# Set-up waits for inputs only, a gate's correction moves to its stage's end, and the first queries' clip goes to VectorE

**Profiler page.** One profiled execution on the slowest core, in us unless ns is written; L12 is line 12 of the kernel. 1 busy time (PEld: TensorE's weight loads), 2 busy tenths in 40 slices (PEclk: granted clock), 3 DMA queues, 4 the chain that ended last, 5 costly groups with the idle time before them and its releaser, 6 DMA issues.

```text
span 1462.5 us, 30992 instructions
## 1 busy us (share of the span) xinstructions
PE 1187.3 (81%) x10362; PEld 835.8 (57%) x10362; DVE 1078.8 (74%) x2986; ACT 868.3 (59%) x2116; POOL 911.1 (62%) x722
## 2 busy tenths in 40 slices
PE   5774888888884799999999999999999984487840
PEld 2333656666663557666666666666666653466730
DVE  5766778888875688878988889888898865243436
ACT  3444455565543588887877878778787772132210
POOL 1226877777752465555586675866768555477773
PEclk8886999999996799999999999999999997698885
DMA  9999990000010223222232332322223211677737
GB/s 329 409 408 409 404 121 2 2 2 2 2 45 2 64 73 80 75 75 72 66 90 77 81 83 67 93 77 81 79 70 93 77 55 44 170 233 203 215 107 235
DMA packets 143915, 178.16 MB, mean 122 GB/s; under 512 B 23568, under 2 KB 106032, under 8 KB 143632
## 3 DMA queue, kind: packets, MB, share of 16 engines
q1 hardware_dynamic: 127200, 152.32, 34.3%
q0 software_dynamic: 7104, 14.66, 2.8%
q10 hardware_dynamic: 9456, 9.21, 2.2%
HBM read 58.98 MB, written 87.78 MB: 100 GB/s over the span
## 4 chain that ended last, share of the span: by engine, by line
PE 38%; DVE 25%; POOL 15%; issue 13%; ACT 4%; DMA 3%; SPq 1%; DVEq 0%; POOLq 0%; ACTq 0%
PE bank L945 27%; POOL y_rows L637 7%; PE pt_banks L1197 5%; PE pt_banks L945 3%; DVE sq_qkn L1534 2%; DVE slab_q L1649 2%; DVE work L1522 2%; POOL x_rows L628 2%; POOL k_hl L580 1%; DVE q_hl L1640 1%; POOL x_rows L594 1%; DVE slab_q L1635 1%; PE bank L1075 1%; DVE ctx_t L1677 1%; POOL q_hl L580 1%
## 5 line engine op out<-in xcount | busy, mean ns | idle before, releaser
L574 POOL TENSOR_TENSOR slab_k<-slab_q 128x512 f32<-128x512 f32 x128 | 210.6, 1664 | 198.4 <-DVE slab_q L1635 197.0
L1649 DVE CUSTOM_DVE_ANT_0 slab_q<-bank,const 128x128 f32<-128x128 f32 (+2 forms) x384 | 181.4, 510 | 88.6 <-PE bank L945 86.5
L806 ACT ACTIVATE slab_v<-pt_banks 128x256 f32<-128x256 f32 (+3 forms) x256 | 179.8, 703 | 112.0 <-PE pt_banks L1197 107.9
L801 ACT ACTIVATE slab_q<-slab_q,low 128x128 f32<-128x128 f32 (+2 forms) x384 | 219.2, 574 | 10.2 <-DVE low L1649 10.1
L1635 DVE TENSOR_TENSOR slab_q<-slab_k,rope 128x1024 f32<-128x1024 f32 x128 | 161.4, 1261 | 3.1 <-DMA slab_k<-slab_k 3.0
L945 PE MATMUL bank<-slab_v,mod_store 128*64 128x512 f32 (+3 forms) x1024 | 154.1, 443 | 8.9 <-issue 8.9
L945 PE MATMUL bank<-k_hl,q_hl 64*128 64x256 f32 (+2 forms) x1152 | 153.1, 371 | 8.5 <-POOL k_hl L580 7.3
L1197 PE MATMUL pt_banks<-const,slab_q 128*128 128x128 f32 x1024 | 152.2, 282 | 4.6 <-ACT slab_v L806 4.6
L637 POOL DMA_INDIRECT y_rows<-slab_v,slab_q x126 | 121.6, 965 | 51.9 <-issue 38.1
L540 POOL TENSOR_SCALAR work<-work,small 128x512 f32<-128x512 f32 x64 | 131.2, 2050 | 29.0 <-ACT work L734 25.1
L1197 PEld LDWEIGHTS pt_banks<-const,slab_q 128*128 128x128 f32 x1024 | 111.0, 141 | 43.4 <-issue 23.9
(11 more groups left out here) (305 smaller groups left out, 2631.7 us busy)
## 6 DMA issues: line engine op xcount, KB each, us to landing
x_rows<-slab_x SPq DMA_DIRECT2D x5, 13000.0 KB, 79.7
slab_k<-slab_k SPq DMA_DIRECT2D x512, 64.0 KB, 2.1
mod_store<-inv_rows SPq DMA_DIRECT2D x128, 128.0 KB
w_in<-w_rows SPq DMA_DIRECT2D x64, 128.5 KB
slab_q<-x_rows SPq DMA_DIRECT2D x126, 65.0 KB
w_in<-w_rows ACTq DMA_DIRECT2D x62, 128.5 KB
w_rows<-in_w SPq DMA_DIRECT2D x2, 2048.0 KB, 55.2
picks<-y_rows SPq DMA_DIRECT2D x4, 768.0 KB, 4.8
```

What stands on the lines that cost most here:

```text
L574: nc.gpsimd.tensor_tensor((q_rot, k_rot)[which][:, u % 2, :], part[:, 2 * which, :], part[:, 2 * which + 1, :], ALU.add).then_inc((q_ready ...
L801: nc.scalar.activation(pr, pr, ACT.Exp, bias=low[:, t, h:h + 1], scale=-1.0, accum_out=rsum[:, u % 2, t, h:h + 1]).then_inc(p_exp, 1)
L806: nc.scalar.activation(pt[:, :, 0:t + 1, t * P:(t + 1) * P], pt_banks[:, :, 0:(t + 1) * P].rearrange("p h (k q) -> p h k q", q=P), ACT.Cop ...
L1649: v.tensor_tensor_reduce(out=prob[t][:, h, :], in0=bank[3 + h][:, score_cols(t)], in1=mask_b[:, SEQ - n:SEQ], scale=1.0, scalar=3e38, op0= ...
```

**Starting point.**

- median of 3 runs: 1465.46 us (1465.41 to 1471.99)
- profiled execution's own time: 1464.27 us
- its span: 1462.5 us
- mean granted TensorE clock: 0.922
- TensorE busy: 1187.3 us (81%)
- VectorE busy: 1078.8 us (74%)
- ScalarE busy: 868.3 us (59%)
- GpSimd busy: 911.1 us (62%)

**Computes.**

```python
sa, ca, ga, sb, cb, gb = (mod[:, 0], mod[:, 1], mod[:, 2], mod[:, 3], mod[:, 4], mod[:, 5])
ga = (2 * (ga >= 0) - 1) * jnp.maximum(jnp.abs(ga), 0.25)
gb = (2 * (gb >= 0) - 1) * jnp.maximum(jnp.abs(gb), 0.25)
h = _layernorm(x) * (1 + ca) + sa
x = x + ga * linear_attention(h)
h = _layernorm(x) * (1 + cb) + sb
x = x + gb * ffn(h)            # softmax attention with rotary positions, then experts

def _features(x, omega, quad_nodes, quad_weights):     # of q and of k, per head
    xn = x / jnp.maximum(jnp.linalg.norm(x, axis=-1, keepdims=True), 1e-12)
    proj = jnp.einsum('bhtd,rhdm->rbhtm', xn, omega)
    arg = jnp.clip(proj * sqrt_2s - s, -20.0, 20.0)
    feat = jnp.exp(arg) / np.sqrt(M)
    return feat * jnp.sqrt(jnp.maximum(quad_weights, 0.0))
```

**Patch.**

- VectorE takes the moments of x before it waits for the constants, and ScalarE's square root of the nodes comes after that of the variances.
- `away_from_zero(5)` moves from ahead of the linear attention to behind its last division.
- TensorE makes the first feature set ahead of the bias product (`bias_qkv` by `wo`), and VectorE clips this set above before it finishes the rotary table and adds the bias product.
- The four tiles of set 1 (the first queries) are clipped below by VectorE and not by GpSimd; GpSimd clips set 0 before it sets up v.

```diff
--- before.py
+++ after.py
@@ -68,7 +68,7 @@
 K_NODE, K_WEIGHT, K_THETA, K_QKV, K_B1, K_END = np.cumsum([0, 1, 1, 1, PAIR * 3, NE]).tolist()
 
 
-SU_NODE, SU_COS, SU_STEPS = 4, 27, 34
+SU_NODE, SU_COS, SU_STEPS = 4, 27, 29
 ROUND = 12582912.0
 _HI = 6.28125
 _MID = float(np.uint32(int(np.float32(2 * np.pi - _HI).view(np.uint32)) & 0xFFFFF000).view(np.float32))
@@ -542,10 +542,12 @@
                     nc.gpsimd.tensor_scalar(kf[:, s % HALF, c], kf[:, s % HALF, c], EXP_LOW, None, ALU.max).then_inc(kf_ready, 1)
 
             pool.wait_ge(v_saved, NB)
-            pool.wait_ge(su_dve, SU_STEPS)
+            pool.wait_ge(su_dve, SU_COS)
+            for f, c in early_clips[:HP]:
+                clip_below(f, c)
             for t in range(TB):
                 set_v(t)
-            for f, c in early_clips:
+            for f, c in early_clips[2 * HP:]:
                 clip_below(f, c)
             for n in range(AUNITS):
                 s, b, j, t = unit_of(n)
@@ -655,11 +657,12 @@
                                      bank[n % 8][:, 0:3 * D].rearrange("p (k d) -> p k d", k=3),
                                      ACT.Copy).then_inc(su_mod_ev, 1)
                 if n == NB:
-                    act.wait_ge(su_dve, SU_NODE)
-                    nc.scalar.activation(root2s, root2s, ACT.Sqrt).then_inc(su_sin, 1)
-            act.wait_ge(su_pool, 3)
+                    act.wait_ge(su_pool, 3)
+                    nc.scalar.activation(c_e[:, 0:1], eps_col, ACT.Sqrt)
             act.wait_ge(ln_var, 1)
             nc.scalar.activation(std[:], mv[:, :, 1], ACT.Sqrt, bias=eps_col).then_inc(ln_std, 1)
+            act.wait_ge(su_dve, SU_NODE)
+            nc.scalar.activation(root2s, root2s, ACT.Sqrt).then_inc(su_sin, 1)
             def save_h(g):
                 act.wait_ge(hT_done, g + 1)
                 nc.scalar.activation(h_t, bank[0][:], ACT.Copy).then_inc(hT_ready, 1)
@@ -750,8 +753,7 @@
                 act.wait_ge(attT_done, b + 1)
                 nc.scalar.activation(att_t[b], bank[4][:], ACT.Copy).then_inc(attT_ready, 1)
 
-            act.wait_ge(su_dve, SU_STEPS)
-            act.wait_ge(su_sin, 3)
+            act.wait_ge(su_sin, 1)
             act.wait_ge(v_saved, NB)
             for f, c in early_clips:
                 feature_exp(f, c)
@@ -1096,13 +1098,14 @@
                     m = nc.tensor.transpose(to[:, t * P:(t + 1) * P], ao_all[:, b * TB + t, :], ident)
                 m.then_inc(xnT_done, 1)
 
+            pe.wait_ge(qknT_saved, 2 * NB)
+            features(0)
             pe.wait_ge(ld_wb, 48)
             for p in range(PAIR):
                 m = mm(bank[7][:, 3 * P:4 * P], bias_qkv[:, p, 2:3].to_broadcast([P, P]), wo[:, p, :], start=p == 0, stop=p == PAIR - 1)
             m.then_inc(ob_done, 1)
-            pe.wait_ge(qknT_saved, 2 * NB)
-            for f in range(3):
-                features(f)
+            features(1)
+            features(2)
             products(0)
             turn_k(0)
             for n in range(AUNITS):
@@ -1413,11 +1416,11 @@
                 m.then_inc(var, 1)
 
 
+            dve.wait_ge(ld_x, 32)
+            moments(None, NT, a1_dve, 1, ln_var)
+
             dve.wait_ge(ld_const, 64)
             link(v.tensor_scalar(root2s, cols[:, K_NODE:K_NODE + 1], 0.0, 2.0, ALU.max, ALU.mult), su_dve, SU_NODE)
-            dve.wait_ge(ld_x, 32)
-            moments(None, NT, a1_dve, 1, ln_var)
-
             brow = rows[0:64, R_BQKV:R_BQKV + 3 * D]
             link(v.tensor_copy(bias_hl[:].bitcast(F32R), brow), bias_link, 1)
             v.tensor_tensor(bias_hl[32:64, :].bitcast(F32R), brow[32:64], bias_hl[32:64, :], ALU.subtract)
@@ -1506,15 +1509,8 @@
                 if g + 2 < NB:
                     make_h(g + 2)
             phase(1, 0.0)
-            away_from_zero(5)
-            dve.wait_ge(su_sin, 3)
-            link(v.tensor_scalar(rope[:, 1, :], rope[:, 1, :], const[:, C_SIGN:C_SIGN + 1], None, ALU.mult), su_dve, SU_STEPS - 1)
-            link(v.tensor_scalar(bias_qkv[:, :, 0], bias_qkv[:, :, 0], -0.125, None, ALU.mult), su_dve, SU_STEPS)
-
-            dve.wait_ge(ob_done, 1)
-            v.tensor_tensor(rows[:, R_OB:R_OB + D], rows[:, R_OB:R_OB + D], bank[7][:, 3 * P:4 * P], ALU.add)
             dve.wait_ge(v_saved, NB)
-            dve.wait_ge(su_sin, 3)
+            dve.wait_ge(su_sin, 1)
 
             def clip_above(f, c):
                 s, is_q = divmod(f, 2)
@@ -1594,7 +1590,19 @@
                                                ALU.mult, ALU.mult)
                 m.then_inc(xn_ready, 1)
 
-            for f, c in early_clips:
+            for f, c in early_clips[:HP]:
+                clip_above(f, c)
+            dve.wait_ge(su_sin, 3)
+            set_up(v.tensor_scalar(rope[:, 1, :], rope[:, 1, :], const[:, C_SIGN:C_SIGN + 1], None, ALU.mult))
+            set_up(v.tensor_scalar(bias_qkv[:, :, 0], bias_qkv[:, :, 0], -0.125, None, ALU.mult))
+            dve.wait_ge(ob_done, 1)
+            v.tensor_tensor(rows[:, R_OB:R_OB + D], rows[:, R_OB:R_OB + D], bank[7][:, 3 * P:4 * P], ALU.add)
+            for f, c in early_clips[HP:2 * HP]:
+                clip_above(f, c)
+            for f, c in early_clips[HP:2 * HP]:
+                dve.wait_ge(exp_done, f * HP + c + 1)
+                v.tensor_scalar(qf[:, f // 2, c], qf[:, f // 2, c], EXP_LOW, wfeat, ALU.max, ALU.mult).then_inc(qw_ready, 1)
+            for f, c in early_clips[2 * HP:]:
                 clip_above(f, c)
             mask(0)
             for n in range(AUNITS):
@@ -1615,6 +1623,7 @@
                     if norm_at(n, first) is not None:
                         work_on(norm_at(n, first))
             divide(AUNITS - 1)
+            away_from_zero(5)
             residual(NB - 1)
             statistics(NB - 1)
             norm_first(NB - 1)
```

**Predicted.** A chain of waits through one engine after another was taken to set the time. Start 3.5 plus passage 11 less stage end 0.8 gave 13.7 us, 13 after loss at the seams: 1452.5 us, range 1448 to 1457.5.

**Effect.** The edit saved 0.93% of the run time.

The changed kernel takes 1451.4 us (median of 9 runs, 1449.44 to 1457.66) against 1465.46 us (9 runs, 1461.16 to 1471.99) before. The ratio is 0.9907, with a 95% interval of 0.9887 to 0.9928: 14 us by the medians, 10.5 to 16.6 us by the interval. The profiled execution took 1449.44 us, its span 1447.6 us.

The account below looks back on a forecast made before the run.

Parts of the forecast that it names:

- the passage: From q/k/v projections to linear attention: first query-key product at about 124 instead of 136, less about 1 us; 11 us remain.
- the end of the stage: End of linear attention: the gate fix, an estimated 4.7 us, falls where VectorE waited 3.97 us; costs about 0.8 us.
- the set-up: Kernel start: moments of x no longer wait for the last small input; first normalised tile about 3.5 us earlier.
- The batches after it keep that: Batch loop after the first normalised tile: the later batches keep the gain of about 3.5 us.
- No later stage should give it back: Stages after the linear attention: none should give back the gain of 13 us.
- The feared way to no gain: Set 1's clips: GpSimd's hold up VectorE's SBUF-only clips, 4 us for each of four, costing 16 us, ending at 1468 us.

**Why the prediction held, and where it did not.**

The forecast was 1452.5 us, faster, and the time was 1451.4 us. The terms for the passage and for the end of the stage held to about 1 us, the term for the set-up mostly did not reach the end of the batch loop in the traced pair, and the claim that the later stages stay as they are was wrong; the misses nearly cancel. That the forecast lies within 1.1 us of the time is therefore partly luck.

**The main cause is the passage into the linear attention, and within it the queries' clip.** The first query-key product needs four key tiles and four query tiles, each clipped below. The kernel before did all eight one after the other on GpSimd, 6.18 us for the keys and then 8.26 us for the queries; TensorE sat idle 7.34 us, and the product started as the last clip ended. In the changed kernel VectorE clips the queries in 2.36 us while GpSimd does the keys. From the end of the batch loop the product starts after 14.1 us instead of 26.4 and the first state (what the first unit leaves for the next) is saved after 24.2 instead of 34.1: 9.9 us of the 14.9 by which the traced spans differ. With the clip alone put back on GpSimd these were 22.0 and 31.6 us and the kernel took 1464.16 us, against 1465.22 for the kernel before timed beside it; its ratio, 0.9977 (0.9959 to 0.9996), and that of the whole change, 0.9907 (0.9887 to 0.9928), are apart. With nothing but the clip's move made to the kernel before, the time was 1460.7 against 1464.75 us. So the clip's move is worth 4 us by itself and 12.8 us when it is taken out of the whole. In the traces the two are 3.9 and 7.4 us at the first state; what the rest of the 12.8 us is stays open.

**The passage: forecast 11 us, measured 9.9.** The gate fix (`away_from_zero(5)` ahead of the first clip) and the bias product ahead of the first features were rightly read as a delay of the first clip. Put back one at a time they cost 4.2 and 2.3 us at the first product, and 2.5 and 0.6 us at the first state. The clip cost 7.9 and 7.4. The pieces overlap: at the first product they add up to 14.4 us where the whole brought 12.35, and the clip alone brought 7.4 us at the first product but 3.9 at the first state, as VectorE's later clips and TensorE's slower clock then decided. The forecast put 1 us on VectorE's third set of clips standing ahead of the mask of the first product. Measured, 2.5 us were given back between first product and first state (10.13 us in the changed kernel against 7.66 before). Most of that is the clock: the second product and the features behind it took 2.08 and 2.09 us, against 1.19 and 1.14 before. With the gate fix or the bias product put back, where the first product came later, the second took 1.16 us again. The granted clock was 0.50 from 123 to 131 us, the 1.2 GHz level, and TensorE had stood idle for 1.6 us ahead of the first product and 3.2 us ahead of the features before it. By the Trainium skill, page TensorE: Matmul & The Clock Gate, section HAM oscillation, waits that recur between short stretches of matmuls throttle the array again and again. The trace agrees in that the low clock stood behind these two waits; its price is 2.08 us against 1.16 for the same sixteen matmuls.

**The set-up: forecast 3.5 us, measured 3.0 at the first tile and 0.9 at the end of the loop.** "The batches after it keep that" is the step that failed. Eight traced loops took 82.8 to 87.5 us, and the four of them that had the changed kernel's code up to there still 83.4 to 87.5. In the pair compared, 2.2 us or more of the gain were there up to the seventh batch. The last batch then took 7.14 us (96.50 to 103.64, by the starts of VectorE's sums for the norms) where it had taken 5.82 before (98.72 to 104.54). TensorE's clock was granted at 1.0 before and at 0.56 to 0.59 after near the start of that batch. Columns: busy time of the five engines, granted clock, DMA share, GB/s; first before, then after.

```profile
94.00:96.00 2.00, 1.66 (x5) 0.48 (x3) 1.93 (x8) 0.80 (x2) 0.00 (x0) 1.00 1.04 412
96.00:98.00 2.00, 1.55 (x13) 1.38 (x13) 0.40 (x2) 1.04 (x3) 1.61 (x3) 1.00 1.03 401
```

```profile
94.00:96.00 2.00, 2.00 (x11) 2.00 (x12) 0.00 (x0) 1.07 (x2) 1.72 (x2) 0.56 1.03 406
96.00:98.00 2.00, 2.00 (x6) 0.98 (x4) 1.45 (x2) 1.44 (x3) 0.00 (x0) 0.59 1.01 404
```

Other traces put the set-up between the two. Four with the moments behind the constants ended the loop at 109.56 to 112.03 us, 110.96 on average, and four with the moments first at 106.89 to 111.10 us, 109.06 on average: 1.9 us, in a scatter as large. With the moments behind the constants again the changed kernel took 1455.32 us, 3.9 us more, though the intervals of the two ratios overlap.

**The end of the stage: forecast a cost of 0.8 us, measured 0.65 to 2.0.** From the last division to the residual it took 4.84 us with the fix there and 4.19 before. With the fix put back in the passage, in a trace where the output projection took 1.16 us and not 2.07, it took 2.82. The fix's 4.7 us hide behind the wait only as far as that wait is long.

**"No later stage should give it back": the later stages gave 4.2 us more.** The softmax attention was 3.7 us and the experts 0.5 us shorter, and none of their code had changed. Some 710 us into the softmax attention the two traces are still within 0.1 us of each other. Of the 3.7 us, 1.9 are one stretch of low clock in the last units, which was longer in both traces of the kernel before (773.4 and 773.6 us for the stage) than in all six others (769.2 to 771.0). Another 1.5 us are a second one, from 1214.7 to 1218.1 us before; six traces had one in this place, and the changed kernel's and the one with the bias product put back did not. That either belongs to the change is not shown, and the variant with the clip put back argues against a simple link: it has the shortest such stage, 769.2 us, and the longest median time of the changed variants. It stays open whether the shift in time moves the low stretches or chance does.

**The feared way to no gain did not happen.** Four clips held by GpSimd for 4 us each would have cost 16 us. The 4 us came from a stretch of the kernel before in which four VectorE instructions took 5.23 us in all, but there only the first was held: it took 4.44 us, behind one GpSimd instruction of 4.65 us that had begun 0.36 us earlier, and the other three took 0.34 us each. The four clips took 475 to 827 ns (2.36 us in all), where a tile of the same size took VectorE 0.49 us with GpSimd idle, and GpSimd's four key clips went from 6.18 to 6.88 us. So the two did hold each other up, by 0.4 and 0.7 us.

```profile
119.04 1.78 POOL L542 TENSOR_SCALAR kf<-kf 128x512 f32<-128x512 f32 x1
119.88 0.47 DVE L1604 TENSOR_SCALAR work<-work,small 128x512 f32<-128x512 f32 x1
```

The Trainium skill, page SBUF — State Buffer, section Who interferes with whom, has the ports that VectorE and GpSimd share as an exclusive lock, which the one that issues first holds for its whole instruction. The wait behind the instruction of 4.65 us agrees with that. The clips do not: the first of them began 0.84 us into a GpSimd clip and was done 0.46 us ahead of its end, and it was GpSimd's clip that took longer, 1.78 us instead of 1.49. The next GpSimd clip, with the end of two of VectorE's inside it, took 1.80 us. As far as spans on GpSimd can be trusted, the lock was not held for the whole instruction here.

The sum, from differences of starts in the two traces: 0.9 (set-up, left at the loop's end) + 9.9 (passage) + 0.4 (units) - 0.5 (end) + 3.7 + 0.5 (later stages) = 14.9 us of span. Without the later stages it is 10.7 us, 3 us short of the 13.7 that was forecast.

**What to carry to other kernels.**

Where the first product of a stage waits for several tiles that one engine finishes in turn, add up that engine's queue first: spreading it over two engines was worth more here (7.4 us at the first state as part of the whole change, 3.9 us by itself) than taking 4.7 us of other work out of the way ahead of it (2.5 us). Move work that nothing soon needs to where its engine waits anyway; here 4.7 us of work met a wait of 3.97 us and cost 0.65 us, and it cost 2.0 us where that wait was 2.59 us. Compare stages by marks (the start of the same instruction in each trace) and not only the totals: with the same code the loop, the units and the later stages differed by 3 to 8 us from trace to trace, while the passage repeated to 0.1 us.

**What the runs showed of the hardware that was not expected.**

- TensorE stopped between equal matmuls of one group, with nothing to wait for that the profile shows. With the gate fix put back it stood still for 4.27 us (206.31 + 0.71 to 211.29 us), and the clock was granted at 0.50 for nearly 7 us from 210 us on; that execution's units took 310.2 us against 302.6. At the same matmul, between the seventh and the eighth of sixteen, the kernel before stood still for 1.14 us and the one with the queries' clip put back for 1.06 us, while the changed kernel ran through; no other such stop between 192 and 222 us was longer than 1.66 us in any trace. So the stop seems tied to a place in the program, and its length varies from trace to trace. The DMA engines were then copying a weight array of 2,048 KB and, in small pieces, 16 KB of `cols` (7,814 packets under 2 KB from 196 to 216 us; `cols` landed 22.8 us after its issue), but the other traces had 7,537 to 8,246 packets there, too. The Trainium skill, page Runtime: NRT & Kernel Launch, section Instruction fetch mechanics, has each engine's instructions refilled in blocks over a DMA queue, at a cost that is mostly hidden. The trace has instruction packets of 16 KB; one began within the stop, at 208.55 us, took 1.24 us and was through 1.5 us before TensorE went on. Such packets took as long in the other traces. If this one was the refill, most of the delay lay ahead of its start or behind its end, and what happened there is not recorded. No run here took the copies away, and the cause stays open.
- With the same code and the same start to 0.2 us (first tile at 23.53 to 23.73 us), the batch loop ended at 106.89, 108.66, 109.59 and 111.10 us. The mean granted clock of these loops was 0.85, 0.76, 0.80 and 0.77: the earliest end had the highest, but the order of the others is not that of the clock, so where the low stretches fall must count as well, or something else does.
